# Attention scores as 32-row tiles of the array, with the softmax shift rows written by DMA

**Profiler page.** The page is one execution under the profiler, slowest core; times in us unless marked ns, Lnnn a source line. Parts: engine busy times, 40 slices in busy tenths (PEclk is TensorE's granted clock), DMA queues, the critical chain, the costliest instruction groups (busy, mean ns, idle before and its releaser), DMA issues.

```text
span 1733.7 us, 23208 instructions
## 1 busy us (share of the span) xinstructions
PE 1463.8 (84%) x7280; PEld 943.2 (54%) x7280; DVE 1268.2 (73%) x2670; ACT 861.7 (50%) x1486; POOL 691.8 (40%) x645
## 2 busy tenths in 40 slices
PE   3469888878897987888888888877699999999997
PEld 2344564554464465455455555435466666666665
DVE  5977878868877876886987886523766776776674
ACT  3324654753572464465457357336355444545543
POOL 3022353262263244335317227225444444554454
PEclk8579899989988988988999899998799999999999
DMA  3000000000000000000000002000000000000000
GB/s 132 1 1 1 1 1 1 1 1 0 0 0 1 0 0 1 0 0 1 0 0 0 1 1 96 1 1 4 1 1 7 7 1 6 6 1 6 6 7 7
DMA packets 4475, 13.03 MB, mean 8 GB/s; under 512 B 892, under 2 KB 1548, under 8 KB 3748
## 3 DMA queue, kind: packets, MB, share of 16 engines
q1 hardware_dynamic: 4388, 12.08, 1.9%
HBM read 9.99 MB, written 2.10 MB: 7 GB/s over the span
## 4 chain that ended last, share of the span: by engine, by line
PE 46%; DVE 30%; issue 12%; POOL 6%; ACT 3%; DMA 1%; SPq 0%; DVEq 0%; POOLq 0%; ACTq 0%
PE S L1106 6%; DVE sc_sb L774 6%; PE S L1108 5%; PE S L1107 5%; DVE m L772 5%; PE V L1106 5%; DVE nm L795 4%; PE S L1200 4%; DVE sc_sb L760 3%; PE S L1201 3%; POOL h_lo L383 3%; PE V L1108 3%; PE V L1107 3%; PE M L1445 2%; PE S L1227 2%
## 5 line engine op out<-in xcount | busy, mean ns | idle before, releaser
L416 POOL TENSOR_TENSOR h_lo<-hs_sb,h_hi 128x512 fp32r<-128x512 f32 x168 | 218.2, 1299 | 267.2 <-ACT h_hi L622 261.0
L485 ACT ACTIVATE scratch<-S 128x1024 f32<-128x1024 f32 (+3 forms) x256 | 173.3, 703 | 221.3 <-PE S L1228 218.3
L795 DVE TENSOR_REDUCE nm<-S 128x2 f32<-128x256 f32 (+3 forms) x256 | 201.7, 819 | 70.5 <-PE S L1201 57.5
L346 POOL TENSOR_TENSOR q_m<-q_g,sm 128x512 fp32r<-128x512 f32 x64 | 71.0, 1109 | 427.4 <-DVE q_g L788 243.3
L1200 PE MATMUL S<-bad,nbig 128*128 128x384 bf16 (+3 forms) x512 | 169.6, 343 | 55.8 <-DVE nm L795 44.9
L1045 DVE TENSOR_TENSOR gu_sb<-sg_sb,S 128x512 f32<-128x512 f32 x168 | 114.8, 683 | 130.7 <-PE S L1108 88.4
L1201 PE MATMUL S<-k_g,q_m 128*128 128x384 f32 (+3 forms) x512 | 201.2, 480 | 0.0
L383 POOL TENSOR_TENSOR h_lo<-scratch,h_hi 128x512 fp32r<-128x512 f32 x128 | 168.3, 1322 | 76.6 <-ACT scratch L534 73.6
L614 ACT ACTIVATE sg_sb<-S 128x512 f32<-128x512 f32 x168 | 100.5, 598 | 166.0 <-PE S L1108 163.5
L1228 PE MATMUL S<-q_m,k_g 128*128 128x256 f32 (+3 forms) x512 | 182.6, 435 | 0.0
L1227 PE MATMUL S<-badT,nbig 128*128 128x256 bf16 (+3 forms) x512 | 152.1, 312 | 25.3 <-POOL q_m L349 15.2
(11 more groups left out here) (246 smaller groups left out, 3510.6 us busy)
## 6 DMA issues: line engine op xcount, KB each, us to landing
x_all<-in_x SPq DMA_DIRECT2D x8, 256.0 KB, 2.7
scratch<-in_w SPq DMA_DIRECT2D x2, 1024.0 KB, 6.0
out<-yout SPq DMA_DIRECT2D x8, 256.0 KB, 2.0
stage<-in_gate SPq DMA_DIRECT2D x1, 1344.0 KB, 5.8
stage<-in_up SPq DMA_DIRECT2D x1, 1344.0 KB, 8.7
stage<-in_down SPq DMA_DIRECT2D x1, 1344.0 KB, 11.4
scratch<-in_proj SPq DMA_DIRECT2D x1, 898.0 KB, 5.1
tri<-in_cmask SPq DMA_DIRECT2D x1, 128.0 KB
```

What stands on the lines that cost most here:

```text
L416: nc.gpsimd.tensor_tensor(h2_lo[:, r, :], hs_sb[:, r, :], h2_hi[:, r, :].bitcast(F32), ALU.subtract).then_inc(lo2_ready.sem, 1)
L485: nc.scalar.activation(probs[:, e % 4, :, 0:w], S[:, 2 * p:2 * p + 2, 0:w], ACT.Exp, scale=SCALE)\
L795: nc.vector.tensor_reduce(nm[:, g, i, 2 * p:2 * p + 2], S[:, 2 * p:2 * p + 2, 0:n_i], AX.X, ALU.max, negate=True).then_inc(max_done.sem, 1)
```

**Timings so far.**

| what | value |
|---|---|
| time, median of 3 (lowest, highest) | 1735.65 us (1732.77, 1738.59) |
| profiled execution, its own time | 1735.55 us |
| its span | 1733.7 us |
| mean granted clock of TensorE | 0.912 |
| busy: PE, DVE, ACT, POOL | 1463.8, 1268.2, 861.7, 691.8 us |
| score matmuls, maximum pass (L1201), 512 | 201.2 us, mean 480 ns |
| score matmuls, soft pass (L1228), 512 | 182.6 us, mean 435 ns |
| mask matmuls of the two passes (L1200, L1227), 512 each | 169.6 and 152.1 us |
| masked queries on GpSimd (L346, L349) | 71.0 and 133.7 us |

**Computes.**

```python
x = x + layernorm(attn_ref(layernorm(x)))     # 16 heads of width 8
x = x + layernorm(ffn_ref(layernorm(x)))      # 8 experts of width 336
# in attn_ref:
idx_scores = where(causal, einsum('bth,bths->bts', wI, relu(qI @ kI)), NEG)
mask = top_k(idx_scores, 64) & causal
attn = softmax(where(mask, q @ k / sqrt(8), NEG)); x = x + (attn @ v) @ wo
# then a router (top 2 of 4) over 4 experts of width 512 with gelu
```

**Change tried.** Score matmuls read 32 rows of `q_g` and `k_g` at a tile position of their own; the two heads of a step have their mask matmuls first and then their score matmuls. The copies `q_m`, the spreading matmul and the VectorE add go; four DMAs of one row each write the transposed maxima into `q_g`. The one-hot matrices and weights of the routing spreads (`esel1`, `wT`, `esel2`, `wT2`) get 128 rows, of which those behind the first 12 or 24 are zero in the one-hot matrices; `wT` lies in `badT`, and GpSimd clears `wT2` once.

```diff
-        q_m = sb("q_m", [P, 2, R, T], F32R)
-        wT = kq_u[0:3 * E1, 0, :].bitcast(BF16)[:, 0:T]
+        wT = badT[:, 0, :]
-        esel1 = sb("esel1", [3 * E1, E1, P], BF16)
+        esel1 = sb("esel1", [P, E1, P], BF16)
-        esel2 = sb("esel2", [3 * E2, N2, P], BF16)
+        esel2 = sb("esel2", [P, N2, P], BF16)
-        wT2 = sb("wT2", [3 * E2, 2, T], BF16)
+        wT2 = sb("wT2", [P, 2, T], BF16)
...
+            def shift_rows(b, g):
+                sp.wait_ge(nmT_ready.sem, nmT_ready.at(b, g + 1))
+                for r in range(R):
+                    k = 32 * r + 3 * DH
+                    sp.dma_start(q_g[k:k + 1, g, :].bitcast(F32), nmT[r:r + 1, :].bitcast(F32)).then_inc(shift_in[g % 2].sem, 16)
...
-            def one_head_each(b, g):
-                nc.gpsimd.tensor_tensor(q_m[:, g % 2, 0, :], q_g[:, g, :].bitcast(F32),
-                                        sm1[:, C_HEAD:C_HEAD + 1].broadcast_to([P, T]), ALU.mult)
-                for r in range(1, R):
-                    last = nc.gpsimd.tensor_scalar(q_m[:, g % 2, r, :], q_g[:, g, :].bitcast(F32),
-                                                   sm1[:, C_HEAD + r:C_HEAD + r + 1], 1.0, ALU.mult, ALU.mult)
-                last.then_inc(qm_ready.sem, 1)
...
-            def shift(b, g):
-                dve.wait_ge(shift_ps.sem, shift_ps.at(b, g + 1))
-                nc.vector.tensor_tensor(q_g[:, g, :], q_g[:, g, :].bitcast(F32), M0, ALU.add).then_inc(qs_ready.sem, 1)
...
                         for r in (2 * p, 2 * p + 1):
                             nc.tensor.matmul(S[:, r, 0:n_i], nbig[:, :], bad[:, i, 0:n_i], start=True, stop=False)
-                            last = nc.tensor.matmul(S[:, r, 0:n_i], q_m[:, g % 2, r, P * i:P * i + P], k_g[:, g, 0:n_i],
-                                                    start=False, stop=True)
+                        for r in (2 * p, 2 * p + 1):
+                            h = slice(32 * r, 32 * r + 32)
+                            last = nc.tensor.matmul(S[:, r, 0:n_i], q_g[h, g, P * i:P * i + P], k_g[h, g, 0:n_i],
+                                                    start=False, stop=True, tile_position=(32 * r, 0))
                         last.then_inc(max_ps.sem, 1)
...
-            def shift_spread(b, g):
-                pe.wait_ge(nmT_ready.sem, nmT_ready.at(b, g + 1))
-                nc.tensor.matmul(M0, selnm[:, :], nmT[:, :], start=True, stop=True).then_inc(shift_ps.sem, 1)
...
+            def scores(b, g, j):
                 w = T - P * j
-                banks_free(b, (True, g, j, p))
-                for r in (2 * p, 2 * p + 1):
-                    nc.tensor.matmul(S[:, r, 0:w], nbig[:, :], badT[:, j, P * j:T], start=True, stop=False)
-                    last = nc.tensor.matmul(S[:, r, 0:w], k_g[:, g, P * j:P * j + P], q_m[:, g % 2, r, P * j:T],
-                                            start=False, stop=True)
-                last.then_inc(exp_ps.sem, 1)
+                for p in range(2):
+                    banks_free(b, (True, g, j, p))
+                    for r in (2 * p, 2 * p + 1):
+                        nc.tensor.matmul(S[:, r, 0:w], nbig[:, :], badT[:, j, P * j:T], start=True, stop=False)
+                    for r in (2 * p, 2 * p + 1):
+                        h = slice(32 * r, 32 * r + 32)
+                        last = nc.tensor.matmul(S[:, r, 0:w], k_g[h, g, P * j:P * j + P], q_g[h, g, P * j:T],
+                                                start=False, stop=True, tile_position=(32 * r, 0))
+                    last.then_inc(exp_ps.sem, 1)
...
             def soft_scores(b, g):
-                pe.wait_ge(qm_ready.sem, qm_ready.at(b, QM["shifted", g]))
+                pe.wait_ge(shift_in[g % 2].sem, shift_in[g % 2].at(b, 16 * R * (g // 2 + 1)))
```

More of the change, by code:

```diff
@@ L50 @@
 C_SPLIT = C_B2 + E1
-C_HEAD = C_SPLIT + 9
-C_GW = C_HEAD + R
+C_GW = C_SPLIT + 9
 N_SMALL1 = C_GW + E1
@@ L70, in at, with build @@
         return b * self.per + n
-def build(nc, x, proj, small1, w1, w2, small2, gate, up, down, cident, cmask, csel, clow, cexp, out):
+def build(nc, x, proj, small1, w1, w2, small2, gate, up, down, cident, cmask, clow, cexp, out):
     cmask, cexp = cmask.bitcast(BF16), cexp.bitcast(BF16)
@@ L122, in build @@
         bad_ready, bad_moved, v_ps, v_ready = sig("bad_ready", NT), sig("bad_moved", NT), sig("v_ps"), sig("v_ready")
-        badT_ps, badT_ready, qm_ready = sig("badT_ps", NT), sig("badT_ready", NT), sig("qm_ready", 2 * G)
+        badT_ps, badT_ready = sig("badT_ps", NT), sig("badT_ready", NT)
+        shift_in = [sig("shift_in0", 16 * R * G // 2), sig("shift_in1", 16 * R * G // 2)]
         NSTEP = 2 * NT
@@ L127, in build @@
         max_ps, max_done = sig("max_ps", NMAX), sig("max_done", NMAX)
-        nmT_ps, nmT_ready, shift_ps, qs_ready = sig("nmT_ps", G), sig("nmT_ready", G), sig("shift_ps", G), sig("qs_ready", G)
+        nmT_ps, nmT_ready = sig("nmT_ps", G), sig("nmT_ready", G)
         exp_ps, exp_ready, av_done = sig("exp_ps", NEXP), sig("exp_ready", NEXP), sig("av_done", G * NT)
@@ L144, in build @@
             sig("consts2_in"), sig("staged2_used"), sig("weights2_hi"), sig("weights2_lo"))
+        wT2_zero = sig("wT2_zero")
         weights2_in = [sig("weights2_in0"), sig("weights2_in1"), sig("weights2_in2")]
@@ L180, in build @@
         causal = sb("causal", [P, T], BF16)
-        selnm = sb("selnm", [R, P], F32R)
-        esel1 = sb("esel1", [3 * E1, E1, P], BF16)
+        esel1 = sb("esel1", [P, E1, P], BF16)
         xm_hi = sb("xm_hi", [P, T], F32R)
@@ L306, in _ @@
                 sp.dma_start(dst[:, :], src).then_inc(consts_in.sem, 16)
-            sp.dma_start(esel1[:, :, :], cexp[0:3 * E1, 0:E1 * P].rearrange("p (e n) -> p e n", e=E1))\
+            sp.dma_start(esel1[:, :, :], cexp[:, 0:E1 * P].rearrange("p (e n) -> p e n", e=E1))\
               .then_inc(consts_in.sem, 16)
-            sp.dma_start(scratch[0:R, 4096:4096 + P], csel).then_inc(consts_in.sem, 16)
             with sp.Fori(1, NB) as b:
@@ L314, in _ @@
             sp.dma_start(stage1[:, 0, 0:N1 * D], w2).then_inc(weights_in[0].sem, 16)
+            def shift_rows(b, g):
[3 more added lines that the diff above has]
+                    sp.dma_start(q_g[k:k + 1, g, :].bitcast(F32), nmT[r:r + 1, :].bitcast(F32)).then_inc(shift_in[g % 2].sem, 16)
+            for b in range(NB - 1):
+                for g in range(G):
+                    shift_rows(b, g)
             sp.wait_ge(split_done.sem, split_done.at(NB - 1, NSPLIT))
@@ L318, in _ @@
                 sp.dma_start(stage2[:, n, 0:cols], src).then_inc(weights2_in[n].sem, 16)
+            for g in range(G):
+                shift_rows(NB - 1, g)
             sp.wait_ge(xmid_done.sem, NB)
-            sp.dma_start(esel2[:, :, :], cexp[0:3 * E2, E1 * P:].rearrange("p (e n) -> p e n", e=N2))\
+            sp.dma_start(esel2[:, :, :], cexp[:, E1 * P:].rearrange("p (e n) -> p e n", e=N2))\
               .then_inc(consts2_in.sem, 16)
@@ L338, in _ @@
             pool.wait_ge(filled.sem, 6)
-            pool.wait_ge(consts_in.sem, 16 * 10)
+            pool.wait_ge(consts_in.sem, 16 * 9)
             def power(dst, src, w, needed, n, done):
@@ L357, in move_mask @@
                     nc.gpsimd.tensor_tensor(bad[:, i, 0:n_i], bad_next[:, i, 0:n_i], one[:, :].broadcast_to([P, n_i]), ALU.mult).then_inc(bad_moved.sem, 1)
-            def first_queries(b, g):
-                pool.wait_ge(split_done.sem, split_done.at(b, HI + G + g + 1))
-                one_head_each(b, g)
             def body(b, tail, ahead, front):
[L364 to L371, removed]
+                if tail:
+                    power(rs, ve, NT, var1_ready, var1_ready.at(b - 1, 1), rstd1_ready)
                 pool.wait_ge(ms_ready.sem, ms_ready.at(b, 1))
@@ L374, in body @@
                 power(rs, ve, NT, pool_step, pool_step.at(b, 1), rms_ready)
-                if ahead:
-                    first_queries(b + 1, 0)
                 for n in range(N1):
@@ L386, in body @@
                     move_mask(b + 1)
-                    first_queries(b + 1, 1)
             power(rsx, vex, 2 * NT, var_ready, 1, rstd_ready)
@@ L395, in _ @@
             move_mask(0)
-            first_queries(0, 0)
-            first_queries(0, 1)
             body(0, False, True, True)
@@ L419, in _ @@
             power(rs, ve, NT, var2_ready, 1, rstd2_ready)
+            nc.gpsimd.memset(wT2[:, :, :], 0.0).then_inc(wT2_zero.sem, 1)
             pool.wait_ge(weights2_hi.sem, len(SPLIT2) + 1)
@@ L438, in _ @@
             weights_high(0)
-            act.wait_ge(consts_in.sem, 16 * 10)
+            act.wait_ge(consts_in.sem, 16 * 9)
             nc.scalar.copy(gw_hi[:, :], sm1[:, C_GW:C_GW + E1]).then_inc(weights_hi.sem, 1)
@@ L539, in body @@
                     if n == WT_AT + LAG1:
-                        if ahead:
-                            act.wait_ge(split_done.sem, split_done.at(b + 1, NSPLIT))
                         act.wait_ge(wT_ps.sem, wT_ps.at(b, 1))
```

(63 more changed lines are left out.)

**After the run.** New time over old: 1.0365, so slower.

The changed kernel took 1798.82 us (median of 4, 1783.71 to 1808.47) against 1734.21 us before on the same chip. The ratio is 1.0365, with a 95% interval of 1.0286 to 1.0443: slower, and outside the range of the prediction.

A forecast was written before the change was run, and what follows sets the result against it. The prediction took attention to be bound mostly by VectorE, with score matmuls between. It summed 22 us (shift adds), 15 us (masked queries) and 14 us (tile overlap) to 51 us less, about 1685 us, range 1648 to 1722 us.

The forecast's parts named there:

- That the overlap of two tiles gives time back: Attention score matmuls: two heads' 32-row matmuls run side by side; half of 80 us is 40 us, 14 us taken.
- That the granted clock would hold: TensorE in attention: the 1685 us forecast charged nothing for a fall of the granted clock.
- the strongest way to a slower kernel: Attention: tiles alternating with full-array matmuls lower the clock, 82 us, about 1765 us; any slowdown over 0.3% had chance 0.12.
- The shift adds and the masked queries off VectorE and GpSimd: Attention: 32 VectorE shift adds of 0.68 us go, 22 us; soft scores' wait for GpSimd's masked queries goes, 15 us.
- The DMA was charged nothing: Attention shift rows: they have a group's length to land, so 0 us, though the first group may wait a little.
- That VectorE is the busiest engine in attention: Attention: VectorE busiest, TensorE next; the chain is mostly VectorE with score matmuls between; no us of its own.

**Why the prediction was wrong.**

The forecast was 51 us faster, 1685 us; the kernel came out 1798.82 us against 1734.21 us before, 65 us slower. The main cause is the score matmuls as 32-row tiles. With nothing changed but these matmuls put back over all 128 rows, the changed kernel took 1641.79 us: the tiles cost 157 us, and all the rest of the change together gains about 94 us (1735.77 us before in those runs). The kernel of that run adds up four heads in each score, so it shows the price of the tiles and is no kernel to use; right scores over 128 rows need masked queries again.

- **That the overlap of two tiles gives time back (14 us were counted).** This step failed. The tiles do overlap: two of 512 columns span 0.50 us together at full clock. But the mask matmuls between them use the whole array, and the array does not do both at once. At full clock a step of two heads with 512 columns took 0.97 us with tiles and 0.91 us with full rows: going to tiles cost 0.11 us and going back 0.21 us beyond the columns, more than the 0.21 us that the overlap saves. With each mask matmul right ahead of its own tile, which doubles the changes and leaves no overlap, the kernel took 2235.47 us. The Trainium skill, "TensorEngine Tiling (Array Packing)", Key Properties, says that changing the tiling mode drains the engine; the trace agrees, with 0.10 and 0.30 us for the two changes at half clock.
- **That the granted clock would hold.** This failed as well, and cost more. A fall of the clock was named as the strongest way to a slower kernel and priced at 1765 us, with 0.12 for any slower outcome. In the loop with attention the mean clock went from 0.92 to 0.77, and in one batch it stayed at the low level, 1.2 GHz, for about 60 us in which TensorE was busy up to 20.00 of 20 us. Two runs that add the same number of matmuls and columns to the changed kernel show what it hung on: over 128 rows the loop's clock rose to 0.88 and the time fell to 1764.24 us; over 32 rows the clock fell to 0.73 and the time rose to 1933.88 us. Their steps have as many changes between tile and full array and are equally long, 2.11 us for 512 columns at half clock, so between these two the rows are what is left (the type differs too, but f32 score matmuls over 128 rows left the clock at 0.94). That does not clear the changes: with twice as many of them and no overlap, the same matmuls gave a clock of 0.64, and whether the changes or the longer time in tiles did that is open. A TensorE that was busy all the time in the profile was not enough to bring the clock back while a share of its matmuls used 32 rows. The masked queries before were three quarters zeros, spread over 128 rows, and the clock stood at 0.92; that fits with rows addressed counting whatever their values, but no run changed the values alone. The Trainium skill, "TensorE: Matmul & The Clock Gate", section "What's actually happening", ties the clock to how busy TensorE has recently been; by the busy time of the trace alone the clock should have come back here, and it did not, so the measurement decides.
- **How the 157 us split.** At full clock the four widths take 0.97, 0.80, 0.64 and 0.46 us a step with tiles and 0.91, 0.68, 0.47 and 0.35 us with full rows, 0.12 us more in the mean. On 512 steps that makes some 60 us for the changes, which is an estimate and leaves out that some steps wait for other engines; the rest goes with the clock. The two were not separated in a run of their own.
- **The shift adds and the masked queries off VectorE and GpSimd (22 + 15 = 37 us).** The direction was right and the size too small. The kernel before with the routing spreads over 128 rows took 1703.44 us and the one with the DMA shift and no masked queries, over full rows, 1641.79 us: 62 us. It also leaves out the spreading matmul of 4 rows and has the two mask matmuls first, and the runs do not tell these shares apart. The DMA was charged nothing, and no row of this shows a cost: its rows landed after 1.7 us in the median, and TensorE has no wait for them among those listed in the changed kernel.
- **The routing spreads.** They were given no term. With them alone over 128 rows the kernel before took 1703.44 us, 32 us less than 1735.77 us, 27 us of it in the second stage: a matmul of 24 rows between two of 128 had been paying the same kind of change in each of 168 blocks. The zero rows cost nothing, since the columns stay the same.
- **That VectorE is the busiest engine in attention, the chain mostly its work, and so sets the limit.** The rows of before do not say so. In the first 60 us of attention in one batch TensorE was busy 49.64 us and VectorE 47.97 us, and of the chain over the loop the lines listed hold 25.0% TensorE and 25.5% VectorE. So a slower TensorE had little to hide behind. In the changed kernel VectorE waited 112.0 us for score matmuls of the maximum pass, twice the 55.7 us of before, and 105.6 us for the transposed outputs, 8.1 us before.

The waits of VectorE (total, times, longest), before:

```profile
DVE rec L803 <- PE M L1112: 8.1, 3, 3.3
```

And after:

```profile
DVE nm L777 <- PE S L1177: 112.0, 182, 3.1
DVE rec L783 <- PE M L1088: 105.6, 16, 15.8
```

**What to carry to other kernels.**

A matmul with few rows between full ones was quicker here over 128 rows, with zeros in the rows that it does not need: it uses the same columns and saves the change of the array each way (0.28 us a block for the routing spreads, 32 us in all). For the scores the clock of the loop was higher too: 0.92 with the masked queries and 0.94 in the kernel that adds up four heads, against 0.77 with tiles. Of the kernels measured that compute the right result, the fastest is the one before with nothing but its routing spreads widened, 1703.44 us. With row tiles, count the changes per step against the columns saved (0.32 us against 0.21 us here); tiles with no full-array matmul between them were not tried. Before a change that puts matmuls of few rows in place of full ones, price the stretch at half clock, above all where it starts at the low level anyway.

**What had not been expected of the hardware.**

Adding 512 full-array matmuls that compute nothing new made the changed kernel 35 us faster (1764.24 us against 1798.82 us), by a loop clock of 0.88 in place of 0.77. The same addition over 32 rows, with steps of the same length, came out 170 us slower than that one (1933.88 us, clock 0.73). The way back from tiles costs more than the way to them (0.30 against 0.10 us at half clock). Without the pairing the loop's clock was 0.64, and the time 437 us above that of the changed kernel, though the matmuls are the same ones in another order.
